# Five K chunks instead of six for a pairwise-product matmul, a last relayout through DRAM, and one layer norm a step sooner

## The chip, the cores and the metric

One core of one Trainium2 chip runs the kernel. The metric is the device time of one execution in microseconds (us); the median of three runs is given. Engines: PE is TensorE (matmuls; PEld its weight loads), DVE is VectorE, ACT is ScalarE, POOL is GpSimd, SP is SyncE, which only issues transfers here (SPq, ACTq: transfers issued by SP and ACT).

## What is computed

A DLRM tower over a batch of 2048 samples: 26 embedding tables are gathered, projected, normalised and mixed to 32 vectors of 128 per sample, a dense vector is projected to a 33rd, all pairwise inner products are taken, and an MLP follows.

```
x = layer_norm(dense_t @ Wd.T, gd, bd)
y = layer_norm(einsum('bnd,ed->bne', sparse_t, Ws), gs, bs)
y = layer_norm(einsum('bne,pn->bep', y, Wsi), gsi, bsi)
y = swapaxes(y, 1, 2)                        # 32 vectors of 128
T = concatenate([x[:, None, :], y], axis=1)  # 33 vectors
Z = einsum('bnd,bmd->bnm', T, T)
Zflat = Z[:, TRIL_I, TRIL_J]                 # 528 pairs
z = layer_norm(Zflat @ Wl.T, gl, bl)         # 512 wide, the first 384 are used
h = concatenate([z, r_dense_t], axis=1)
h = maximum(h @ W_top1 + b_top1, 0.0)
h = maximum(h @ W_top2 + b_top2, 0.0)
y = h @ W_top3
```

## The kernel before

The batch is cut into 16 tiles of 128 samples. Every engine walks the same list of steps, written out by hand: tile t has steps k = 0 to 7, and each step carries one chunk of 16 samples (s = 8t + k) through a pipeline: the projection (y0) of chunk s, the mixing (y1) of chunk s-1, the products (z) of chunk s-2. Later stages of earlier tiles are spread over the same steps. After tile 15 a drain of eight more steps (t = 16) and `last_tile` follow.

- **Gathers.** POOL issues 26 indirect transfers per tile (L381), each for 128 rows, into one of two buffers. PE transposes them in four batches (`embed_transposes`, L398): the first batch (eight gathers) of tile t+1 in step 6 of tile t, the others (six gathers each) in steps 0, 2 and 4 of tile t+1. ACT makes `emb_hi`, DVE `emb_lo` of each batch.
- **Step.** PE: y0 (L561), y1 (L572), then what `before_z` puts there, the 32 small matmuls of z (L499), then what `behind_z` puts there. ACT: y0sq and its root (L767, L771), y1sq (L777), root sd (L755), z_copy to `zt` (L733). DVE: y0s (L1017), the reduction (L1023), nbuf (L1002).
- **Relayout.** When a tile's last chunk is in `zt` (ACT, step 1 of the next tile), SP writes `zt` in four transfers to a scratch in DRAM (L354) and, once they have landed, reads it back in seven (L360) into `zs`, where the pairs lie along the partitions, as rows of K. These seven blocks are PAIR_PARTS: blocks of eight q by eight or sixteen p fill five chunks of 128 rows, and a sixth chunk has 66 rows (64 for the products with the constant and the dense vector, two for sums, which ACT places). ACT rounds `zs` to `zs_hi` in steps 4 and 5 (L744, chunks 0 to 2, then 3 to 5), DVE subtracts for `zs_lo` in steps 5 and 6 (L1043).
- **Wl.** `wl_matmul` (L439) multiplies with `wl_hi` and `wl_lo`, three passes of 512 columns a chunk: chunks 0 and 1 in step 6, 2 and 3 in step 7, 4 and 5 in step 0 of the tile after.
- **LN and MLP.** DVE takes the statistics in step 0 and the norm in step 1 (L868, L878), PE transposes in step 2 (L517), ACT (in the drain DVE) scales into `top_in`, PE runs top1 in steps 3 to 5 (L470), top2 in step 7 and step 0 (L478), top3 in step 1 (L487). ACT does the ReLUs of h1 (L711, step 6) and h2 (L718, step 0).
- **Last tile.** Its relayout doesn't go through DRAM: 28 transfers from `zt` to `zs` on the queues of POOL, SP and ACT (L301), with 128 bytes in a piece. Meanwhile PE does tile 14's top1, the dense part of tile 15's top1 (`last_dense`, L597) and tile 14's top2, then tile 15's Wl chunk by chunk (L607).

Of the kernel before, what the change touches and what calls it, by code (L numbers as in the profile page):

```python
# [12 lines left out]
P = 128  # L13
# [4 lines left out]
E = 128  # L18
# [18 lines left out]
EXTRA = 66  # L37
# [19 lines left out]
LAST_MOVES = [(part, j) for part in sorted(PAIR_PARTS, key=lambda part: part[3]) for j in range(QUAD)]  # L57
LAST_QUEUES = ["pool", "sp", "act", "pool", "sp", "pool", "sp"]
LAST_ON = {name: [m for i, m in enumerate(LAST_MOVES) if LAST_QUEUES[i % len(LAST_QUEUES)] == name]
           for name in ("sp", "act", "pool")}  # L60
LAST_COUNT = {name: [16 * sum(part[3] == cc for part, _ in moves) for cc in range(ZQ)] for name, moves in LAST_ON.items()}
# [22 lines left out]
def dlrm_tower(nc, rows, ids, row_offsets, dense, ws, mix, bs_row, gs_rows, wd, wl_pairs, wl_x, pick_p, pick_q, ident,  # L84
               cols, w1, w2, y):
    where, n_cols = columns()
    with ExitStack() as ctx:
# [35 lines left out]
        wl_extra = sb("wl_extra", [EXTRA, MAXD])  # L123
# [6 lines left out]
        fold_z = sb("fold_z", [P, PAIR_CHUNKS, EXTRA])  # L130
        fold_x = sb("fold_x", [PROJ, EXTRA])
# [32 lines left out]
        x_sums = sb("x_sums", [EXTRA, P])  # L164
# [61 lines left out]
        last_z_in = {name: [sem(f"last_z_{name}{cc}") for cc in range(ZQ)] for name in LAST_ON}  # L226
# [71 lines left out]
        def last_move(queue, moves, name):  # L298
            for (p0, n_p, q0, cc, row), j in moves:
                n_q = PAIR_Q if cc < PAIR_CHUNKS else 2  # L300
                queue.dma_start(zs[LAST % 2][row:row + n_p * n_q, cc, 32 * j:32 * j + 32],  # L301
                                zt[LAST % 2][32 * j + p0:32 * j + p0 + n_p, q0:q0 + n_q, :]
                                ).then_inc(last_z_in[name][cc], 16)
# [7 lines left out]
        def _(sp):  # L311
# [25 lines left out]
            def tile(it, b):  # L337
# [10 lines left out]
                if earlier(t - 1):  # L348
# [4 lines left out]
                    for j in range(QUAD):  # L353
                        sp.dma_start(scratch[1 - b][:, :, 32 * j:32 * j + 32], zt[1 - b][32 * j:32 * j + 32, :, :]  # L354
                                     ).then_inc(z_out[1 - b], 16)
                    sp.wait_ge(z_out[1 - b], (it + b) * (16 * QUAD))
                    for p0, n_p, q0, cc, row in PAIR_PARTS:
                        n_q = PAIR_Q if cc < PAIR_CHUNKS else 2
                        part = 0 if cc < ZS_PARTS[0][1] else 1
                        sp.dma_start(zs[1 - b][row:row + n_p * n_q, cc, :],  # L360
                                     scratch[1 - b][p0:p0 + n_p, q0:q0 + n_q, :]).then_inc(zs_in[1 - b][part], 16)
# [4 lines left out]
            last_move(sp, LAST_ON["sp"], "sp")  # L366
# [6 lines left out]
        def _(pool):  # L373
# [13 lines left out]
            last_move(pool, LAST_ON["pool"], "pool")  # L387
# [3 lines left out]
        def _(pe):  # L391
# [22 lines left out]
            def fold_matmul(k):  # L414
# [5 lines left out]
                for cc in range(2 * k, min(2 * k + 2, PAIR_CHUNKS)):  # L420
                    nc.tensor.matmul(p_out[0:EXTRA, :], fold_z[:, cc, :], wl_raw[:, cc, :], start=cc == 0, stop=False)
                if k == 2:
                    nc.tensor.matmul(p_out[0:EXTRA, :], fold_x[:], wlx_raw[:], start=False, stop=True
                                     ).then_inc(fold_mm, 1)

            def wl_matmul(t, k):
# [9 lines left out]
                for cc in WL_STEPS[k]:  # L436
                    n = P if cc < PAIR_CHUNKS else EXTRA
                    for z, w in ((zs_hi, wl_hi), (zs_hi, wl_lo), (zs_lo, wl_hi)):
                        last = nc.tensor.matmul(p_out[:], z[0:n, cc, :], w[0:n, cc, :],  # L439
# [64 lines left out]
            def before_z(it, b, k):  # L504

                t = tile_no(it, b)
                if k == 0 and exists(t - 2):
                    wl_matmul(t - 2, 2)
                if k in (6, 7) and earlier(t - 1):
                    wl_matmul(t - 1, k - 6)  # L510
                if isinstance(t, int) and t * CHUNKS + k in (6, 7, 8):
                    fold_matmul(t * CHUNKS + k - 6)
                if k == 2 and exists(t - 2):
# [19 lines left out]
            def behind_z(it, b, k):  # L533
# [14 lines left out]
                if k == 0 and exists(t - 3):  # L548
                    top2_matmul(t - 3, 1)

            def step(it, b, k):
# [30 lines left out]
                if not exists(t):  # L582
                    before_z(it, b, k)
                behind_z(it, b, k)
# [15 lines left out]
            def last_tile():  # L600
                top2_matmul(LAST - 1, 1)
                pe.wait_ge(zn_ready, LAST)
                for cc in range(ZQ):
                    n = P if cc < PAIR_CHUNKS else EXTRA
                    pe.wait_ge(last_lo_ready, cc + 1)
                    for z, w in ((zs_hi, wl_hi), (zs_hi, wl_lo), (zs_lo, wl_hi)):
                        last = nc.tensor.matmul(p_out[:], z[0:n, cc, :], w[0:n, cc, :],  # L607
# [45 lines left out]
        def _(act):  # L653
# [17 lines left out]
            def x_sum_copy(t):  # L671
# [3 lines left out]
                nc.scalar.activation(x_sums[CONST_ROW:EXTRA, :], p_out[CONST_ROW:EXTRA, 0:P], ACT.Identity,  # L675
                                     bias=c("one", 0, CONST_ROW, EXTRA)).then_inc(sx_ready, 1)

            def x_sum_place(t, b):
# [3 lines left out]
                nc.scalar.copy(zs[b][CONST_ROW:EXTRA, ZQ - 1, :], x_sums[CONST_ROW:EXTRA, :]).then_inc(sums_placed, 1)  # L682
# [482 lines left out]
```

## Time and profile before

| | |
|---|---|
| median of three runs | 585.93 us (584.61, 585.93, 587.72) |
| the profiled execution's own time | 583.63 us |
| its span, first to last instruction | 581.8 us |
| granted TensorE clock, mean | 0.994 |
| busy: PE, ACT, DVE, POOL | 91%, 75%, 73%, 69% |

Busy time is each engine's own; the shares say who works most, not who ends last. The chain of work that ended last, followed back through the releases, gives PE 55%, POOL 18%, ACT 10% and DVE 8% of the span.

### The profile page before, as it was taken

Reading aid. Unit: us, or ns where it says so; the run is one execution under the profiler, and the core shown is the slowest. Engines: PE = TensorE matmul, PEld = TensorE weight load, DVE = VectorE, ACT = ScalarE, POOL = GpSimd, SP = SyncE. Lnnn points to the kernel's source line nnn. Section 1 sums busy time; section 2 is a strip of 40 time slices with the busy share of each in tenths; the row PEclk is TensorE's granted clock in tenths of the full one; section 3 lists DMA queues with packets and bytes.
Section 4 is the critical chain, followed back from the end, with each engine's and each line's share of the span. In section 5 each row is a group of like instructions: output and inputs, shape, how many; then the busy total and the mean of one; then the engine's idle time right before and its main releaser. Section 6 shows DMA issues by size and latency. Waiting matters only on the chain.

```text
span 581.8 us, 19617 instructions
## 1 busy us (share of the span) xinstructions
PE 527.6 (91%) x7518; PEld 455.8 (78%) x7518; DVE 425.4 (73%) x1108; ACT 438.6 (75%) x1879; POOL 404.3 (69%) x432
## 2 busy tenths in 40 slices
PE   1679789999999999999999999999999999999987
PEld 0565677888788887888888788888888798888875
DVE  4487878777687877877787878777787777778632
ACT  1397788878787888878788887878788887878631
POOL 5777777777777777777777777777777777772040
PEclk9999989999999999999999999999999999999998
DMA  6311414233141423214141423314142322313010
GB/s 221 115 29 28 90 49 80 57 64 76 27 94 47 82 56 66 73 35 85 46 92 47 81 58 64 77 28 92 47 88 52 67 71 42 77 38 76 10 26 1
DMA packets 102534, 37.12 MB, mean 64 GB/s; under 512 B 79936, under 2 KB 95369, under 8 KB 102186
## 3 DMA queue, kind: packets, MB, share of 16 engines
q1 hardware_dynamic: 88243, 22.02, 17.0%
q0 software_dynamic: 13696, 13.81, 10.8%
q8 instruction: 60, 0.98, 0.7%
q14 instruction: 31, 0.25, 0.1%
q10 hardware_dynamic: 504, 0.06, 0.1%
HBM read 27.11 MB, written 8.36 MB: 61 GB/s over the span
## 4 chain that ended last, share of the span: by engine, by line
PE 55%; POOL 18%; ACT 10%; DVE 8%; issue 8%; DMA 1%; SPq 0%; DVEq 0%; ACTq 0%
POOL emb L381 18%; PE p_mlp L470 10%; PE p_y L572 9%; PE p_out L439 9%; PE p_y L561 7%; PE p_z L499 7%; PE p_mlp L478 5%; PE p_emb L398 3%; ACT top_in L796 2%; ACT y0sq L767 2%; DVE nbuf L1002 2%; ACT emb_hi L658 2%; DVE y0s L1017 2%; DVE zn_sb L878 1%; DVE v_sb L1023 1%
## 5 line engine op out<-in xcount | busy, mean ns | idle before, releaser
L381 POOL DMA_INDIRECT emb<-in_rows,idx_sb x416 | 397.6, 956 | 129.7 <-issue 126.5
L767 ACT ACTIVATE y0sq<-p_y 104x128 f32<-104x128 f32 x512 | 134.6, 286 | 14.4 <-PE p_y L561 13.5
L572 PE MATMUL p_y<-mix_sb,y0s 105*128 105x128 f32 x1024 | 139.0, 279 | 1.0 <-DVE y0s L1017 0.7
L572 PEld LDWEIGHTS p_y<-mix_sb,y0s 105*128 105x128 f32 x1024 | 126.7, 193 | 5.0 <-DVE y0s L1017 4.7
L767 ACT ACTIVATION_READ_ACCUMULATOR y0sq<-p_y 104x1 f32 x512 | 111.3, 218 | 0.0
L1002 DVE SCALAR_TENSOR_TENSOR nbuf<-p_y,gs_out,r_sb 128x512 f32<-128x512 f32 x128 | 96.2, 752 | 4.5
L1017 DVE TENSOR_TENSOR y0s<-p_y,r_sb 104x512 f32<-104x512 f32 x128 | 88.5, 691 | 4.5
L499 PEld LDWEIGHTS p_z<-nbuf 128*32 128x32 f32 x4096 | 44.6, 110 | 57.3 <-DVE nbuf L1002 38.9
L1000 DVE RECIPROCAL r_sb<-sd_sb 128x16 f32<-128x16 f32 x128 | 32.2, 251 | 76.4 <-ACT sd_sb L755 74.2
L1023 DVE TENSOR_REDUCE v_sb<-y1sq 128x16 f32<-128x512 f32 x128 | 86.4, 675 | 1.5 <-ACT y1sq L777 1.5
L777 ACT ACTIVATE y1sq<-p_y,gs_out 128x512 f32<-128x512 f32 x128 | 85.6, 669 | 2.1 <-PE p_y L572 2.1
L733 ACT COPY zt<-p_z 128x136 f32<-128x136 f32 x128 | 51.2, 400 | 47.4 <-PE p_z L499 43.0
L470 PE MATMUL p_mlp<-top_in,w_sb 128*128 128x128 f32 x600 | 85.1, 282 | 1.1 <-DVE top_in L1032 1.1
L561 PE MATMUL p_y<-ws_hi,emb_hi 128*104 128x256 f32 x256 | 83.2, 325 | 1.6 <-DVE emb_lo L885 1.6
L499 PE MATMUL p_z<-nbuf 128*32 128x34 f32 x4096 | 59.1, 198 | 23.3 <-DVE nbuf L1002 22.0
L470 PEld LDWEIGHTS p_mlp<-top_in,w_sb 128*128 128x128 f32 x600 | 73.6, 191 | 5.5 <-issue 2.9
L561 PE MATMUL p_y<-ws_hi,emb_lo 128*104 128x256 f32 x256 | 72.5, 283 | 0.0
L561 PE MATMUL p_y<-ws_lo,emb_hi 128*104 128x256 f32 x256 | 72.5, 283 | 0.0
L755 ACT ACTIVATE sd_sb<-v_sb,eps_sb 128x16 f32<-128x16 f32 x128 | 40.9, 320 | 21.3 <-DVE v_sb L1023 18.3
L1014 DVE RECIPROCAL r_sb<-sd_sb 104x4 f32<-104x4 f32 x128 | 22.6, 176 | 35.1 <-ACT sd_sb L771 32.4
L561 PEld LDWEIGHTS p_y<-ws_hi,emb_hi 128*104 128x104 f32 x256 | 44.0, 172 | 4.2 <-issue 1.9
L561 PEld LDWEIGHTS p_y<-ws_lo,emb_hi 128*104 128x104 f32 x256 | 44.1, 172 | 0.0
(136 smaller groups left out, 752.7 us busy)
## 6 DMA issues: line engine op xcount, KB each, us to landing
z_pairs<-zt SPq DMA_DIRECT2D x60, 136.0 KB
emb<-in_rows,idx_sb POOLq DMA_INDIRECT x416, 2.4
zs<-z_pairs SPq DMA_DIRECT2D x60, 64.0 KB
dense_x<-in_dense SPq DMA_DIRECT2D x16, 128.0 KB
top_in<-in_dense SPq DMA_DIRECT2D x15, 128.0 KB, 2.1
zs<-z_pairs SPq DMA_DIRECT2D x45, 32.0 KB
wl_raw<-in_wl_pairs SPq DMA_DIRECT2D x1, 1280.0 KB, 6.0
w_sb<-in_w SPq DMA_DIRECT2D x1, 1280.0 KB, 9.2
```

Of the source, the lines that this page charges most:

```text
L381: nc.gpsimd.indirect_dma_start(emb[b][:, i, h, :], None, rows, bass.IndirectOffsetOnAxis(ap=idx[:, b, blk:blk + 1], axis=0),).then_inc(row ...
L439: last = nc.tensor.matmul(p_out[:], z[0:n, cc, :], w[0:n, cc, :], start=cc == 0 and z is zs_hi and w is wl_hi, stop=cc == ZQ - 1 and z is ...
L470: last = nc.tensor.matmul(p_mlp[:, mo * P:(mo + 1) * P], w1_sb[:, kc, mo * P:(mo + 1) * P], top_in[:, kc, :], start=kc == 0, stop=kc == ZK ...
L499: last = nc.tensor.matmul(p_z[32 * j:32 * j + 32, g * ZCOLS:(g + 1) * ZCOLS], nbuf[m][:, slot, 0:PROJ], nbuf[m][:, slot, :], start=True, s ...
L561: last = nc.tensor.matmul(p_y0[k % 2][0:ROWS, g2 * 256:(g2 + 1) * 256], x[:, ROWS * g:ROWS * (g + 1)], w[:].rearrange("p h e -> p (h e)"), ...
L572: last = nc.tensor.matmul(p_y1[m][:, g * P:(g + 1) * P], y0s[m][:, g, :], mix_sb[:].rearrange("r j p -> r (j p)"), start=True, stop=True)
L733: nc.scalar.copy(zt[bz][:, :, GPC * kz:GPC * (kz + 1)].rearrange("p q g -> p g q"), p_z[:, 0:GPC * ZCOLS].rearrange("p (g q) -> p g q", g= ...
L767: last = nc.scalar.activation(y0sq[:, m, g, :], p_y0[m][0:ROWS, g * E:(g + 1) * E], ACT.Square, accum_out=ss[:, m, g:g + 1])
L777: nc.scalar.activation(y1sq[:].rearrange("e s p -> e (s p)"), p_y1[m][:], ACT.Square, scale=gs_out[:]).then_inc(sq_ready, 1)
L1002: nc.vector.scalar_tensor_tensor(nbuf[m][:, :, 0:PROJ], p_y1[m][:].rearrange("e (s p) -> e s p", p=PROJ), gs_out[:], r1[:].unsqueeze(2).to ...
L1017: nc.vector.tensor_tensor(y0s[m][0:ROWS], p_y0[m][0:ROWS].rearrange("r (g e) -> r g e", e=E), r0[:, m, :].unsqueeze(2).to_broadcast([ROWS, ...
L1023: nc.vector.reduce_sum(v1[:], y1sq[:], axis=AX_X).then_inc(v1_ready, 1)
```

## The change

1. The pairs are cut in blocks of four q instead of eight (PAIR_Q = 4): the products of pairs fill 4.5 chunks of 128 rows instead of 5. Rows 64 to 127 of the fifth chunk hold the two sum rows (64, 65) and 62 rows for 31 of the 32 vectors; because the vectors are centred over the 32, the last one is the negative sum of the others and is folded into the weights (`fold_s`, `fold_gx`). Wl has five chunks; the third step of `wl_matmul` has one chunk instead of two. A tile's read-back is nine transfers instead of seven, 64 to 128 rows each.
2. The last tile's relayout goes through the scratch: SP and POOL write two quarters each, all three queues wait for all four writes, then SP reads four blocks, POOL three, ACT two. ACT's part stands in its own instruction order.
3. Tile 14's third Wl step moves from step 0 of the drain to step 7 of tile 15, with the LN statistics behind it on DVE; the norm goes to step 0, the transposes (now into `p_emb`) too, the scaling into `top_in` to step 1.

```
-PAIR_Q = 8
+PAIR_Q = 4
 PAIR_CHUNKS = 5
-PAIR_PARTS = [(0, 16, 0, 0, 0), (16, 16, 0, 1, 0), (8, 16, 8, 2, 0), (24, 8, 8, 3, 0), (24, 8, 24, 3, 64),
-              (16, 16, 16, 4, 0)]
-ZQ = PAIR_CHUNKS + 1
-PAIR_PARTS.append((0, PROJ, PROJ, PAIR_CHUNKS, 0))
+PAIR_PARTS = [(0, 32, 0, 0, 0), (4, 28, 4, 1, 0), (28, 4, 28, 1, 112), (8, 24, 8, 2, 0), (24, 8, 24, 2, 96),
+              (12, 20, 12, 3, 0), (20, 12, 20, 3, 80), (16, 16, 16, 4, 0)]
+ZQ = PAIR_CHUNKS
+KEPT = PROJ - 1
+X_ROW = CONST_ROW + 2
+PAIR_PARTS.append((0, KEPT, PROJ, ZQ - 1, X_ROW))
-WL_STEPS = {0: (0, 1), 1: (2, 3), 2: (4, 5)}
+WL_STEPS = {0: (0, 1), 1: (2, 3), 2: (4,)}
+LAST_READS = {"sp": (0, 2, 4, 7), "pool": (1, 5, 8), "act": (3, 6)}
...
+        def pair_read(queue, b, i):
+            p0, n_p, q0, cc, row = PAIR_PARTS[i]
+            n_q = PAIR_Q if i < len(PAIR_PARTS) - 1 else 2
+            return queue.dma_start(zs[b][row:row + n_p * n_q, cc, :], scratch[b][p0:p0 + n_p, q0:q0 + n_q, :])
+        def last_reads(queue, name):
+            queue.wait_ge(last_z_out_sp, 32)
+            queue.wait_ge(last_z_out_pool, 32)
+            for i in LAST_READS[name]:
+                pair_read(queue, LAST % 2, i).then_inc(last_z_in[name][PAIR_PARTS[i][3]], 16)
+        def pair_write(queue, b, j):
+            return queue.dma_start(scratch[b][:, :, 32 * j:32 * j + 32], zt[b][32 * j:32 * j + 32, :, :])
...
# SP, behind the loop (POOL the same with j in (2, 3)):
-            last_move(sp, LAST_ON["sp"], "sp")
+            for j in (0, 1):
+                pair_write(sp, LAST % 2, j).then_inc(last_z_out_sp, 16)
+            last_reads(sp, "sp")
...
# PE, before_z:
-                if k == 0 and exists(t - 2):
+                if k == 0 and exists(t - 2) and exists(t):
                     wl_matmul(t - 2, 2)
+                if k == 7 and is_last(t):
+                    wl_matmul(t - 1, 2)
# PE, step, behind z and before_z:
+                if k == 0 and is_last(t - 1):
+                    top2_matmul(t - 3, 1)
+                    pe.wait_ge(zn_ready, LAST)
+                    for kc in range(ZK):
+                        last = nc.tensor.transpose(p_emb[:, kc * P:(kc + 1) * P], zn[:, kc * P:(kc + 1) * P],
+                                                   ident_sb[:])
+                    last.then_inc(z_tp, 1)
+                if k == 1 and is_last(t - 1):
+                    pe.wait_ge(y_ready, LAST - 1)
# ACT, step:
-                if k == 1 and exists(t - 2):
+                if k == (1 if exists(t) else 0) and exists(t - 2):
...
                 if k == 1 and is_last(t - 1):
-                    y_copy(t - 3)
+                    h2_relu(t - 3)
                 if is_chunk(s - 2):
                     z_copy(it, b, k)
                 if k == 1 and is_last(t - 1):
-                    act.wait_ge(zt_ready, TILES * CHUNKS)
-                    last_move(act, LAST_ON["act"], "act")
+                    y_copy(t - 3)
+                    last_reads(act, "act")
# DVE, step:
-                if k == 0 and exists(t - 2):
+                if k == 0 and exists(t - 2) and exists(t):
                     out_statistics(t - 2)
-                if k == 1 and exists(t - 2):
+                if k == 1 and exists(t - 2) and exists(t):
                     out_norm(t - 2)
-                if k == 2 and is_last(t - 1):
+                if k == 7 and is_last(t):
+                    out_statistics(t - 1)
+                if k == 0 and is_last(t - 1):
+                    out_norm(t - 2)
+                if k == 1 and is_last(t - 1):
                     dve.wait_ge(z_tp, LAST)
```

The preparation of the weights (`fold_gains`, `fold_matmul`, `wl_extra`) writes the same products in the new places: five small DVE operations for the constant row become one, three subtractions and one scaling are added, and the fold matmuls have 128 output rows instead of 66.

## Rows read from the trace of the kernel before

**Rows 1.** The page: costliest group, and the chain by engine.
```profile
PE 55%; POOL 18%; ACT 10%; DVE 8%; issue 8%; DMA 1%; SPq 0%; DVEq 0%; ACTq 0%
...
L381 POOL DMA_INDIRECT emb<-in_rows,idx_sb x416 | 397.6, 956 | 129.7 <-issue 126.5
```

**Rows 2.** Timeline of POOL, three gathers: start us, us, what, [idle before].
```profile
143.43 0.94 POOL L381 DMA_INDIRECT emb<-in_rows,idx_sb  x1 [0.30 <-issue]
...
504.31 0.95 POOL L381 DMA_INDIRECT emb<-in_rows,idx_sb  x1 [0.30 <-issue]
...
526.78 0.94 POOL L381 DMA_INDIRECT emb<-in_rows,idx_sb  x1 [0.30 <-issue]
```

**Rows 3.** Timeline of PE, transposes of gathered rows.
```profile
147.39 0.33 PE L398 MATMUL p_emb<-ident_sb,emb 128*128 128x128 f32 x1 [0.65 <-DMA emb<-in_rows,idx_sb]
...
511.52 0.66 PE L398 MATMUL p_emb<-ident_sb,emb 128*128 128x128 f32 x4
...
535.31 0.55 PE L398 MATMUL p_emb<-ident_sb,emb 128*128 128x128 f32 x3
```

**Rows 4.** Busy by stretch: us; PE, PEld, DVE, ACT, POOL; PE clock; DMA share, GB/s.
```profile
147.70:511.90 364.20, 350.26 (x5159) 307.25 (x5158) 280.79 (x713) 296.74 (x1285) 276.13 (x290) 1.00 0.30 64
```

**Rows 5.** Who waited for whom, 0 to 147.7 us: total, times, longest.
```profile
PEld p_emb L398 <- DMA emb<-in_rows,idx_sb: 7.2, 7, 2.4
```

**Rows 6.** Landing times of the gathers issued at 143.43 and at 504.31.
```profile
DMA to landing us min/median/max: 3.9/3.9/3.9
...
DMA to landing us min/median/max: 2.3/2.3/2.3
```

**Rows 7.** The chain of waits in tile 10: Wl in steps 7 and 0.
```profile
347.72 1.41 PE p_out L439 x6
...
352.21 1.41 PE p_out L439 x6
```

**Rows 8.** Timeline of ACT: ReLU of h2 (tile 10) and h1 (drain).
```profile
355.41 0.62 ACT L718 ACTIVATE h_sb<-p_mlp,col_sb 128x128 f32<-128x128 f32 x2 [0.82 <-PE p_mlp L478]
...
562.01 1.14 ACT L711 ACTIVATE h_sb<-p_mlp,col_sb 128x128 f32<-128x128 f32 x4 [6.31 <-PE p_mlp L470]
```

**Rows 9.** Timeline of all engines at 213.4 us.
```profile
213.41 0.55 DVE L1043 TENSOR_TENSOR zs_lo<-zs,zs_hi 128x384 fp32r<-128x384 f32 x1
...
213.63 1.34 POOL L381 DMA_INDIRECT emb<-in_rows,idx_sb  x1 [0.30 <-issue]
```

**Rows 10.** Timeline of SP in tile 10: scratch writes, then reads.
```profile
359.06 3.07 SPq L354 DMA_DIRECT2D z_pairs<-zt  x4
364.69 4.54 SPq L360 DMA_DIRECT2D zs<-z_pairs  x7
```

**Rows 11.** Transfers that write zs, from issue to landing.
```profile
DMA to landing us min/median/max: 1.8/2.0/3.2
```

**Rows 12.** Timeline of ACT in tile 10: first part of zs_hi.
```profile
370.90 0.51 ACT L744 CAST zs_hi<-zs 128x384 fp32r<-128x384 f32 x1
```

**Rows 13.** The chain of waits in the drain.
```profile
550.29 1.60 PE p_out L439 x6
...
556.14 1.06 DVE top_in L1032 x3
...
557.25 4.73 PE p_mlp L470 x40
561.98 1.79 PE p_y L597 x16
...
565.55 4.22 PE p_out L607 x18
```

**Rows 14.** Timeline of the last relayout's issues on SP and ACT.
```profile
555.73 7.64 SPq L301 DMA_DIRECT2D zs<-zt  x12
...
555.74 3.25 ACTq L301 DMA_DIRECT2D zs<-zt  x4
```

**Rows 15.** Transfers that write zs: POOL's direct ones, ns min/median/max.
```profile
L301 POOL DMA_DIRECT2D zs<-zt x12: 564/635/672, 556.0 to 561.9; - x12
```

More of the change, by code:

```diff
@@ L163, in dlrm_tower @@
         xn = sb("xn_sb", [P, E])
-        x_sums = sb("x_sums", [EXTRA, P])
+        x_sums = sb("x_sums", [X_ROW, P])
         x_t = [sb(f"x_t{b}", [P, P]) for b in range(2)]
@@ L225, in dlrm_tower @@
         z_out = [sem(f"z_out{b}") for b in range(2)]
-        last_z_in = {name: [sem(f"last_z_{name}{cc}") for cc in range(ZQ)] for name in LAST_ON}
+        last_z_out_sp = sem("last_z_out_sp")
+        last_z_out_pool = sem("last_z_out_pool")
+        last_z_in = {name: [sem(f"last_z_{name}{cc}") for cc in range(ZQ)] for name in LAST_READS}
         last_hi_ready = sem("last_hi_ready")
@@ L353, in tile @@
                     for j in range(QUAD):
-                        sp.dma_start(scratch[1 - b][:, :, 32 * j:32 * j + 32], zt[1 - b][32 * j:32 * j + 32, :, :]
-                                     ).then_inc(z_out[1 - b], 16)
+                        pair_write(sp, 1 - b, j).then_inc(z_out[1 - b], 16)
                     sp.wait_ge(z_out[1 - b], (it + b) * (16 * QUAD))
-                    for p0, n_p, q0, cc, row in PAIR_PARTS:
-                        n_q = PAIR_Q if cc < PAIR_CHUNKS else 2
+                    for i, (_, _, _, cc, _) in enumerate(PAIR_PARTS):
                         part = 0 if cc < ZS_PARTS[0][1] else 1
-                        sp.dma_start(zs[1 - b][row:row + n_p * n_q, cc, :],
-                                     scratch[1 - b][p0:p0 + n_p, q0:q0 + n_q, :]).then_inc(zs_in[1 - b][part], 16)
+                        pair_read(sp, 1 - b, i).then_inc(zs_in[1 - b][part], 16)
             for t in range(TILES + 1):
@@ L365, in _ @@
             sp.wait_ge(zt_ready, TILES * CHUNKS)
-            last_move(sp, LAST_ON["sp"], "sp")
+            for part in range(2):
+                sp.wait_ge(zs_in[LAST % 2][part], (TILES // 2 - 1) * (16 * ZS_READS[part]))
+            for j in (0, 1):
+                pair_write(sp, LAST % 2, j).then_inc(last_z_out_sp, 16)
+            last_reads(sp, "sp")
             sp.wait_ge(y_ready, TILES)
@@ L386, in _ @@
             pool.wait_ge(zt_ready, TILES * CHUNKS)
-            last_move(pool, LAST_ON["pool"], "pool")
+            for part in range(2):
+                pool.wait_ge(zs_in[LAST % 2][part], (TILES // 2 - 1) * (16 * ZS_READS[part]))
+            for j in (2, 3):
+                pair_write(pool, LAST % 2, j).then_inc(last_z_out_pool, 16)
+            last_reads(pool, "pool")
         @block.tensor
@@ L547, in behind_z @@
                     top2_matmul(t - 2, 0)
-                if k == 0 and exists(t - 3):
+                if k == 0 and exists(t - 3) and exists(t):
                     top2_matmul(t - 3, 1)
@@ L818, in last_tile @@
                 for cc in range(ZQ):
-                    for name in LAST_ON:
+                    for name in LAST_READS:
                         if LAST_COUNT[name][cc]:
```

90 lines of the change are left out of this document (42 added, 48 removed).

## The prediction, made before the changed kernel was run

> **What bounds the kernel now.** I read the page first, then the chain of waits, then the timelines. By busy share PE leads with 91%, but POOL, which issues the 416 row gathers, has a line of its own: 397.6 us busy and 126.5 us of "issue" idle [rows 1], together 524 us, in which it waits for nobody but once. POOL holds 18% of the chain [rows 1]. So two rates run side by side.
> The gather stream: number 111 (from 0; the eighth of tile 4, the last that its first batch of transposes needs) starts at 143.43, number 397 (the eighth of tile 15) at 504.31, the last, 415, at 526.78 [rows 2]. That is 360.9 us for 11 tiles, 32.8 us a tile. An undisturbed gather takes 0.94 + 0.30 = 1.248 us from start to start, 26 of them 32.46 us; the rest, 3.8 us over the 304 gathers from 111 on, is in stretched ones.
> PE: at tile 4's first batch it still waits for the gather (0.65 us, start 147.39); tile 15's first batch starts at 511.52 without a wait [rows 3]. That is 364.1 us for 11 tiles, 33.1 us a tile, 350.3 of 364.2 us busy at a granted clock of 1.00 [rows 4]. PE's weight loads waited for gathers 7 times, all before 147.7 [rows 5]. So the first quarter is bound by gathers, the rest by PE's order, with short stretches over ACT and DVE. PE's distance behind the gathers is small: number 397 lands 2.3 us after its start [rows 6], at 506.6, and the last of the four transposes starts at about 511.8, **5.2 us later**. That is the room which a faster PE finds.
>
> **The change, part by part.**
> *The sixth chunk.* In the chain six passes of 128 rows take 1.41 us, and so do three of 128 with three of 66 [rows 7]: rows of K are free, and the chunk costs three passes, 0.70 us a tile, all in step 0. Behind them on PE stands top2 and behind that ACT's ReLU of h2, for which ACT idled 0.82 us [rows 8]; ACT's sd and y0sq, and DVE's nbuf, are queued behind it, so the 0.70 passes through. Before 147.4 it buys nothing (gathers bind). From tile 4's first batch to tile 15's lie 11 such steps: 7.7 us. PE would need 33.1 - 0.7 = 32.4 us a tile.
> *What of it the gathers leave.* PE can't pass number 397's landing. With the stream as it is: 5.2 us. The landing can take 3.9 instead of 2.3 us, as for number 111 [rows 6] (SP's dense loads go out in the same step): 3.6 us. On the other side, stretched gathers coincide with DVE's zs_lo: DVE runs it from 213.41 to 213.96, and the gather of 213.63 takes 1.34 instead of 0.94 [rows 9]; all fourteen gathers over 1.0 us after tile 4 start inside such a zs_lo. Its second half shrinks from 384 to 256 columns, and once PE waits for gathers the two no longer drift across each other: the longer PE waits, the earlier zs_lo lies against the next gather, so a stretch moves them out of collision. If all 3.8 us went, PE's full 7.7 would count. Bounds 3.6 and 7.7; I take half the stretches gone, less half of the longer landing: 5.2 + 1.9 - 0.8 = **6.3 us**. The later batches of tile 15 have room too (the last gather lands at 529.1, its transposes start at 535.31 [rows 3]), so step 0 of tile 15 gives its **0.7 us** more.
> *Other halves.* zs_hi and zs_lo lose 128 columns once a tile (about 0.13 us on ACT and DVE, in steps where PE binds): nothing. Setup (folded weights, memsets, fold matmuls 128 wide at the same 512 columns) changes by tenths before the first tiles and lies under the gathers: nothing; uncovered it would be at most 0.5 us either way.
> *Nine reads instead of seven on SP.* The first part of zs needs five reads, not three. In tile 10 they start at 364.69, 4.54/7 = 0.65 us each [rows 10], so the fifth starts at 367.3 and lands 2.0 (median) to 3.2 us (longest) later [rows 11], at 369.3 to 370.5; ACT's zs_hi comes at 370.90 [rows 12]. Hidden by 0.4 to 1.6 us. Without that cover ACT waits there, the copy to emb_hi and sd queue behind it, and DVE's nbuf behind those. The ninth read lands by 373, four tenths of a step before it is wanted; SP's next loads wait for PE's step 5 anyway.
> *Drain, LN a step sooner.* Now six Wl passes (1.60 us, three of them tile 14's sixth chunk) stand in step 0 of the drain, then top2, ReLU, nbuf, LN, transposes, top_in, and top1 starts at 557.25 [rows 13]. After: one chunk (0.70) runs at the end of step 7, the statistics (0.9) go ahead of the next nbuf and push it by 0.6; the last chunk's y1 ends 0.7 later, its y1sq and reduction at 551.6, the norm at 552.3, the last nbuf at 553.4, top_in's 1.06 behind it, and top1 starts at 554.6: 2.6 us sooner. The last zt copy ends at 554.4, not 555.7. PE then has top1 4.73, dense 1.79 and top2 (sixteen passes like dense, 1.79) [rows 13] and could start tile 15's Wl at 562.9, with 15 passes in 3.5 instead of 18 in 4.2 us. If nothing else bound, that is 2.6 + 0.7 = 3.3 us (3.1 with PE's hand-overs).
> *Drain, last relayout.* Now: 28 moves on three queues, SP's last issue ending at 563.4 [rows 14], all under PE's 8.3 us; Wl hardly waits. After: two writes on SP and two on POOL, each 1,088 pieces of 128 bytes; ACT waits for all four in its own order, issues two reads (3.25/4 = 0.8 each [rows 14]), and only then does ReLU of h1 (1.14 [rows 8]), which top2 (1.8) needs. So Wl starts at z_out + 4.5 us, z_out being the landing of the last write, or at 562.9. Four writes on SP alone take from 359.06 to 364.69, 5.6 us [rows 10]. From 554.4 two queues should need 5.3: z_out 559.7, Wl at 564.2. POOL's part is not in the trace: its direct moves of 128 and of 64 pieces take 0.56 to 0.67 us [rows 15], so a write costs between 0.6 and 0.57 x 1088/128 = 4.8 us: z_out from 559.7 to 554.7 + 9.6 + 1.8 = 566.1, Wl from 564.2 to 570.6. As 64 pieces cost what 128 do, I take a value nearer the low end, about 2 us a write: z_out 560.8, Wl at 565.3 and its end at 568.8 instead of 569.8: **1.0 us** gained. Bounds: 3.1 gained, 4.3 lost.
> The Trainium skill (DMA: Bandwidth & Descriptors, Anatomy of one DMA) gives a copy about 2.0 us plus bytes at 436 GB/s and calls descriptor generation small; for 136 KB that is an estimate of 2.3 us, z_out would be 558.1, and the drain would gain the full 3.1. The same page (Why small descriptors are slow) speaks against the change: short pieces cost extra toward HBM, not between SBUF and SBUF. The row of four writes at 5.6 us bears out the second more than the first.
> **Sum:** 6.3 + 0.7 + 1.0 = 8.0 us off the profiled execution's 583.63 (span 581.8): 575.6. The median of the runs shown is 585.93, 2.3 above it; there the forecast is **577.9 us**.
>
> **Rivals.**
> 1. *PE stays the bound* (0.17): stretches vanish, landings stay at 2.3, POOL writes quickly: 7.7 + 0.7 + 3.1 = 11.5, 574.4 us. For it: PE's new 32.4 us a tile against the undisturbed 32.46. Against: landings like the 3.9.
> 2. *POOL's writes are late* (0.20): 4.8 us each, 6.3 + 0.7 - 4.3 = 2.7 gained, 583.2; with 3.5 us each about 5 gained, 580.9. For it: a gather of 128 rows takes 0.94 us.
> 3. *The reads come late in every tile* (0.08): the fifth lands 1.5 us later than I have it, ACT's wait eats the 0.7, and only the drain's 1 us is left: 585.
> 4. *The last relayout turns it slower* (0.05): if POOL pays the gather's 0.94/128 = 7.3 ns for each piece, a write takes 8 us, z_out is 572.5, Wl starts at 577, and 10.7 are lost against 7.0 gained: 589.6. It decides from 6.1 us a write (z_out 568.7) on. Against: its direct moves show at most 4.4 ns a piece.
> By the Trainium skill (Perfetto Trace Analysis, DMA Instruction — SWDGE) a POOL row ends when its descriptors are written, so POOL's rows after will show this price directly.
> My forecast (gathers bind, the drain gives back part) has 0.50, its own range 575 to 581.
>
> **Numbers.** A difference of 0.5% (2.9 us) is about what a measurement here can tell from none. The range: 574.2 (all bounds good) to 582.8 (3.6 + 0.7 - 1.2 gained); the far end of rival 2, and 3 and 4, stay out, about 2 in 10. Faster than 583.0: 0.50 + 0.17 + 0.16 + 0.02 = 0.85; within: 0.10; slower: 0.05.
>
> **What would show it.** PE waits for gathers in most tiles, where now it does in none after 147.4; a tile takes 32.5 to 32.8 us; the last gather starts at 523 to 527; the 66-row passes are gone; in the drain ACT idles for the four writes and PE for ReLU of h1, 1 to 3 us, and POOL's two writes take about 2 us each. I am wrong if PE has no such waits, if ACT's zs_hi waits for reads, or if a write on POOL takes over 4 us.

## The result, and the profile of the changed kernel

The changed kernel took 583.42 us (median of 12 runs, 580.6 to 586.03), the kernel before beside it 587.83 (12 runs): ratio **0.9933** [0.9913, 0.9954], 3.9 us less, where 8.0 were forecast. In a later group it had 0.9958 [0.9936, 0.9981]. Its profiled execution, 580.6 us with a span of 578.8, is 3.0 us below that of before. It is the shortest of its twelve, so what made the median execution 2.8 us longer is in no profile here. Two executions that took 1,207 us (c1) and 2,734 us (the kernel before, beside e3, e8, e9 and e10) are left out of the ratios.

The page first: the chain, as in [rows 1], and ScalarE's split of zs in the table of waits (us in total, times, longest).

```profile
PE 38%; POOL 31%; issue 12%; ACT 7%; DVE 5%; DMA 5%; SPq 2%; ACTq 0%; DVEq 0%
L394 POOL DMA_INDIRECT emb<-in_rows,idx_sb x416 | 397.1, 955 | 130.1 <-issue 126.5
```
```profile
ACT zs_hi L770 <- DMA zs<-z_pairs: 16.3, 18, 2.1
ACT zs_hi L848 <- DMA zs<-z_pairs: 3.2, 1, 3.2
```

POOL's stream is what it was. New are the waits: 18 of the 30 splits of the main loop wait for a read, where none did before [rows 12].

The transposes of the gathered rows (timeline, PE), against [rows 3]:

```profile
246.99 0.33 PE L415 MATMUL p_emb<-ident_sb,emb 128*128 128x128 f32 x1 [0.69 <-DMA emb<-in_rows,idx_sb]
...
507.80 0.66 PE L415 MATMUL p_emb<-ident_sb,emb 128*128 128x128 f32 x4
...
531.00 0.55 PE L415 MATMUL p_emb<-ident_sb,emb 128*128 128x128 f32 x3
```

Tile 15's first batch stands 3.7 us sooner, its last 4.3 us sooner. After tile 4, PE waits for a gather once (0.69 us). The gathers themselves came no sooner: numbers 111 and 397 (timeline of POOL) start 1.4 us later and 0.04 us sooner than in [rows 2].

```profile
144.82 0.94 POOL L394 DMA_INDIRECT emb<-in_rows,idx_sb  x1 [0.30 <-issue]
...
504.27 0.94 POOL L394 DMA_INDIRECT emb<-in_rows,idx_sb  x1 [0.30 <-issue]
```

From one tile's first batch of transposes to the next tile's, tile 4 takes 33.8 us, about as before, and most later ones take 32.4 us, but those from 245.75 to 312.24 take 33.2 each, that from 442.05 takes 33.4. One of these, by the timelines of SP's queue and of ScalarE (one fence each) and by the chain in order of time (start, us, what):

```profile
291.87 3.34 SPq L315 DMA_DIRECT2D z_pairs<-zt  x4
299.26 6.63 SPq L305 DMA_DIRECT2D zs<-z_pairs  x9
```
```profile
305.15 0.51 ACT L770 CAST zs_hi<-zs 128x384 fp32r<-128x384 f32 x1 [2.13 <-DMA zs<-z_pairs]
305.57 0.47 ACT L683 CAST emb_hi<-p_emb 128x384 fp32r<-128x384 f32 x1
```
```profile
301.49 0.77 SPq L305
...
302.30 2.82 DMA zs<-z_pairs
...
305.15 0.02 ACT zs_hi L770
...
305.57 0.47 ACT emb_hi L683
306.04 0.21 ACT sd_sb L781
...
306.56 0.76 DVE nbuf L1032
...
307.37 0.46 PE p_z L514 x32
```

The nine reads take 6.63 us, 0.74 each; in [rows 10] seven took 0.65 each. The fifth starts at 301.49, and ScalarE has waited 2.13 us when it lands. Behind its split stand emb_hi and sd, behind these nbuf, and PE's z of that step comes late.

The drain: the chain from the last zt copy to the end of Wl, then PE's own rows, and the granted clock by stretch (busy time of PE, PEld, DVE, ACT, POOL, clock, share and rate of the transfers). They answer to [rows 13, 14].

```profile
549.65 0.40 ACT zt L759
...
550.34 0.82 POOL z_pairs L315
551.16 5.30 DMA z_pairs<-zt
...
556.55 1.36 ACTq L305
...
557.93 0.76 ACTq L305
...
558.74 0.15 ACT h_sb L737
...
559.94 3.78 PE p_mlp L493 x16
563.72 4.48 PE p_out L632 x15
```
```profile
550.19 4.73 PE L485 MATMUL p_mlp<-top_in,w_sb 128*128 128x128 f32 x40 [0.61 <-ACT y_rows L750]
559.94 3.78 PE L493 MATMUL p_mlp<-h_sb,w_sb 128*128 128x128 f32 x16 [3.23 <-ACT h_sb L737]
```
```profile
555.00:557.00 2.00, 1.71 (x16) 1.52 (x14) 0.00 (x0) 0.00 (x0) 0.00 (x0) 1.00 0.23 59
557.00:559.00 2.00, 0.00 (x0) 0.00 (x0) 0.00 (x0) 0.26 (x1) 1.16 (x2) 0.97 0.30 94
559.00:561.00 2.00, 1.06 (x5) 1.06 (x6) 0.87 (x4) 1.76 (x8) 1.26 (x1) 0.50 0.20 53
561.00:563.00 2.00, 2.00 (x11) 2.00 (x11) 0.12 (x1) 0.00 (x0) 0.00 (x0) 0.50 0.11 14
563.00:565.00 2.00, 2.00 (x8) 1.71 (x7) 0.29 (x1) 0.82 (x3) 0.00 (x0) 0.50 0.01 4
```

Top1 of tile 14 starts 7.1 us sooner than in [rows 13], 4.3 of it from the loop. POOL's write costs POOL 0.82 us, and yet the writes land at 556.5, 6.4 us after the last zt. ScalarE waits for them, issues its two reads (2.1 us), and only then comes the ReLU. PE has stood idle for 3.2 us, its granted clock falls from 1.00 to 0.50, and the sixteen passes that took 1.79 us take 3.78.

### The profile page after: what moved, and what is told of

The parts are those of the page before. It is cut to its first block, busy times and chain, and to the rows that moved or that the text cites. A ratio compares the mean times of both kernels' runs of the same rounds, so it can differ in the third digit from the quotient of the medians.

```text
span 578.8 us, 19533 instructions
## 1 busy us (share of the span) xinstructions
PE 519.6 (90%) x7470; PEld 449.2 (78%) x7470; DVE 422.3 (73%) x1103; ACT 436.0 (75%) x1878; POOL 401.5 (69%) x425
## 4 chain that ended last, share of the span: by engine, by line
PE 38%; POOL 31%; issue 12%; ACT 7%; DVE 5%; DMA 5%; SPq 2%; ACTq 0%; DVEq 0%
POOL emb L394 31%; PE p_y L589 7%; PE p_mlp L485 6%; PE p_out L454 6%; PE p_y L578 5%; PE p_z L514 5%; PE p_mlp L493 4%; DMA z_pairs<-zt 3%; PE p_emb L415 2%; ACT y0sq L793 2%; ACT top_in L822 1%; DVE nbuf L1032 1%; ACT emb_hi L683 1%; SPq L305 1%; DMA zs<-z_pairs 1%
## 5 line engine op out<-in xcount | busy, mean ns | idle before, releaser
L514 PEld LDWEIGHTS p_z<-nbuf 128*32 128x32 f32 x4096 | 44.7, 110 | 60.2 <-DVE nbuf L1032 45.3
L1030 DVE RECIPROCAL r_sb<-sd_sb 128x16 f32<-128x16 f32 x128 | 32.2, 251 | 78.0 <-ACT sd_sb L781 71.5
L759 ACT COPY zt<-p_z 128x136 f32<-128x136 f32 x128 | 51.0, 399 | 32.4 <-PE p_z L514 30.8
L415 PE MATMUL p_emb<-ident_sb,emb 128*128 128x128 f32 x208 | 39.4, 297 | 5.6 <-DMA emb<-in_rows,idx_sb 5.4
```

The lines of the kernel that those rows point to most:

```text
L415: last = nc.tensor.transpose(p_emb[:, (i - lo) * P:(i - lo + 1) * P], emb[b][:, i, :, :].rearrange("p h d -> p (h d)"), ident_sb[:])
L514: last = nc.tensor.matmul(p_z[32 * j:32 * j + 32, g * ZCOLS:(g + 1) * ZCOLS], nbuf[m][:, slot, 0:PROJ], nbuf[m][:, slot, :], start=True, s ...
L759: nc.scalar.copy(zt[bz][:, :, GPC * kz:GPC * (kz + 1)].rearrange("p q g -> p g q"), p_z[:, 0:GPC * ZCOLS].rearrange("p (g q) -> p g q", g= ...
```

## The experiments

Ratios are to the kernel before on the same chip. "Loop" is the start of tile 15's last transposes in the profile (535.3 before, 531.0 changed), "drain" the stretch from there to the end of the span (46.5 and 47.8), "relayout" that from the start of the last zt copy to the start of the last split (9.3 and 14.3). Drains come from one profile each and differ for the same code: the kernel before has 46.5 and, in e8, 48.3 us; the changed drain has 45.7 us in e1 and 48.3 in e9 and e10. Runs were made in four groups, each on its own chip with its own executions of the kernel before: e1, e2, e4, e7; e3, e8, e9, e10; c1, e5, e12, e14; f1 to f4.

**Late reads and gathers in the main loop.** One edit of the split's halves, one of the number of reads, one of the number of gathers:

```diff
-ZS_PARTS = [(0, 3), (3, ZQ)]
+ZS_PARTS = [(0, 2), (2, ZQ)]                                       # e1
-for i, (_, _, _, cc, _) in enumerate(PAIR_PARTS):
+LOOP_PARTS = [(0, 32, 4 * cc, cc, 0) for cc in range(4)] + PAIR_PARTS[-2:]
+for i, (_, _, _, cc, _) in enumerate(LOOP_PARTS):                  # e9, e10
-for i in range(BLOCKS):
+for i in range(BLOCKS - (1 if t >= 2 else 0)):                     # e7, e10; e8 on the kernel before
```

> The changed kernel, with the first half of the split made of chunks 0 and 1 (three reads) and the second of chunks 2 to 4 (six reads), where it was 0 to 2 (five reads) and 3 to 4 (four). Theory R (the reads come late): in the changed kernel's trace 18 of 30 ScalarE splits wait for a read, 16.3 us in all, and two tiles of 33.3 us stand among tiles of 32.4; the third read lands about 1.5 us ahead of the fifth, so the waits fall to under 6 us, both long tiles shorten to about 32.4, and the time falls by 1.0 to 2.5 us against the changed kernel (583.4, so 581 to 582.4). Theory P (PE's own work sets the tile, and the waits of ScalarE are room it has): the waits fall all the same and the time moves by under 0.5 us.

Measured: 0.9926 [0.9903, 0.9950], not to be told from the changed kernel. The waits fell only from 16.3 to 12.2 us: they moved to the second half, whose reads end when they did. The sum of these waits says little by itself, though: c1 below, the changed kernel once more, has 7.9 us of them and a loop as long (530.69).

> The changed kernel with 24 gathers a tile instead of 26 from tile 2 on (the two of block 12 are left out, their rows stay those of tiles 0 and 1, so the output is of other rows). Theory G (the forecast's: POOL's gather stream holds the main loop once PE's work per tile is less): the main loop shortens by 3 us or more, 580 or less, and PE has no waits for gathers. Theory P (PE and the chain through ScalarE set the tile in the changed kernel, the stream only in tiles 4 and 7, where PE waits 0.75 and 0.69 us): 1 to 1.5 us less at most (582 to 583).

Measured: 0.9884 [0.9848, 0.9921], 2.9 us below 0.9933, with intervals that overlap. Both theories are half right. Its undisturbed tiles take 32.2 to 32.4 us, so the stream of 32.46 costs only a tenth or two in each; tile 4 takes 32.5 instead of 33.8. But one tile takes 36.3 us, for a late read and what follows:

```profile
462.00:470.00 8.00, 6.21 (x95) 5.58 (x82) 4.16 (x10) 4.88 (x20) 6.07 (x7) 0.91 0.25 56
470.00:474.56 4.56, 4.56 (x56) 3.98 (x54) 2.58 (x7) 2.28 (x12) 0.00 (x0) 0.78 0.24 65
```

ScalarE waited 2.84 us for a read there, PE 1.79 us for nbuf, and the granted clock went down after it. The same happened in one tile of e4 below (36.1 us, a wait of 2.79 us), and in none of the other eight profiles with nine reads on SP.

> The changed kernel, with six reads a tile in the main loop instead of nine: the three chunks made of two pieces are read as one piece each (pairs of other components, so the output is another), the last tile's relayout as it is. SP's issue of the reads falls from 6.6 us to about 4.4, as short as before the change. Theory R (late reads take 2 to 3 us of the expected gain): ScalarE's waits for reads fall from 16 us to under 4, the tiles of 33.2 to 33.4 us shorten to 32.4, ratio to the kernel before 0.988 to 0.991 where the change had 0.9933. Theory G (the gather stream of 32.5 us a tile takes back what the reads give): the waits go, the tiles stay as the stream has them, and the ratio stays within 0.001 of 0.993.

Measured: **0.9852** [0.9820, 0.9883], 4.7 us below the changed kernel. That is more than either theory had. One wait of 0.39 us is left of ScalarE's eighteen. PE now waits for gathers in the batches from 259.4, 276.7 and 407.1 (1.28, 0.63 and 0.56 us): some of the waits that the forecast expected come when the reads are in time. The one profile doesn't show where the 4.7 us lie. Tile 15's first batch starts at 505.62 instead of 507.80, but tile 4's had started 2.0 us sooner as well, at 145.16, so the eleven tiles take 360.5 us, where the changed kernel took 360.7.

> Both limits taken off: six reads a tile and 24 gathers from tile 2 on. With 24 gathers alone the changed kernel had ratio 0.9884. If the two limits add up, every tile takes 32.2 to 32.4 us, and the ratio is 0.983 to 0.986, that is the 574 to 576 us of the forecast's first rival on its scale. If late reads are only room that PE has anyway, 0.988 again.

Measured: **0.9791** [0.9762, 0.9820], 574.91 us. That is below the range of both theories. From tile 4 on all tiles take 32.2 to 32.5 us. The two limits add up: 8.3 us below the changed kernel, where e7 and e9 had 2.9 and 4.7.

> The kernel before with 24 gathers a tile instead of 26 from tile 2 on. Its tiles of 33.0 to 33.2 us are PE's own by the forecast, with gathers that wait for PE. Theory P: nothing beyond 1 us (ratio 0.998 to 1.000), so that the gathers hold only the changed kernel. Theory D (the gathers disturb all tiles of both kernels, by sharing the transfers' and VectorE's time, not by holding PE): as much as in the changed kernel, 0.995.

Measured: 0.9976 [0.9952, 1.0000], between the theories. The gathers held the kernel before by about 1.4 us, hardly clear of nothing, and the changed one by 2.9 (3.6 with six reads, e10 against e9); that the second is more is likely, not shown.

> The changed kernel with a full output: halves of the split made of chunks 0, 1 and 2 to 4, and the last two of the nine reads issued by ScalarE at the end of step 3, where it waits for reads otherwise; SP issues seven (about 5.1 us). Six reads a tile instead of nine gave ratio 0.9852. Theory R (what those gave came from reads that land in time): ScalarE's waits for reads fall from 16 us to under 6, ratio 0.988 to 0.991. Rival: ScalarE's own 1.4 us of issue in each tile delay what PE waits for, and it is no better than the changed kernel, 0.993 to 0.998.

```diff
+ACT_READS = (7, 8)
+if k == 3 and earlier(t - 1):
+    act.wait_ge(z_out[1 - b], (it + b) * (16 * QUAD))
+    for i in ACT_READS:
+        pair_read(act, 1 - b, i).then_inc(zs_in[1 - b][1], 16)
```

Measured: 0.9911 [0.9881, 0.9940], beside 0.9958 of the changed kernel (the control c1 below): 2.8 us, with intervals that just overlap; theory R's figure, not the rival's. ScalarE's waits in the loop fall to 3.1 us, and tile 15's last transposes start at 528.65. With this edit in f3 and f4 below they start at 529.87 and 532.25.

**The drain.** Direct moves in place of the scratch (e2), ScalarE's reads later (e4), the layer norm alone (e3):

> The changed kernel, with the last relayout made again by direct moves from zt to zs on three queues (36 of them, since there are nine pieces by four rows, in the old pattern of seven), the layer norm of tile 14 still a step sooner. Theory S (the scratch's round trip and ScalarE's stop behind it cost the drain 3 us: PE waits 3.2 us for the ReLU of h1 and its granted clock halves): the last chunk lands at about 562, PE does not wait for that ReLU, its clock stays above 0.8 up to the last Wl, and the time is 2 to 4 us below the changed kernel (579.4 to 581.4). Theory N (the last chunk sets the end, and the direct moves' issue of about 10 us on SP and POOL is as long as the round trip): within 1 us of the changed kernel, with a wait for the last chunk of the same length.

```diff
-for i in LAST_READS[name]:
-    pair_read(queue, LAST % 2, i).then_inc(last_z_in[name][PAIR_PARTS[i][3]], 16)
+for i, j in LAST_READS[name]:           # 9 pieces x 4 rows, over three queues in the old pattern
+    queue.dma_start(zs[LAST % 2][row:row + n_p * n_q, cc, 32 * j:32 * j + 32],
+                    zt[LAST % 2][32 * j + p0:32 * j + p0 + n_p, q0:q0 + n_q, :])
```

Measured: 0.9944 [0.9923, 0.9965]; theory S fell and theory N held. The PE wait for the ReLU went, but the relayout is as long: 14.6 us. SP's queue shows why:

```profile
551.00 7.92 POOL L314 DMA_DIRECT2D zs<-zt  x14 [23.99 <-ACT zt L755]
559.40 2.56 POOL L314 DMA_DIRECT2D zs<-zt  x2 [0.48 <-issue]
550.74 12.24 SPq L314 DMA_DIRECT2D zs<-zt  x15
550.74 4.23 ACTq L314 DMA_DIRECT2D zs<-zt  x5
```

Fifteen moves on SP at 0.82 us, where twelve took 0.64 each in [rows 14]. PE waits 2.4 and 0.9 us for chunks instead.

> The changed kernel, with ScalarE's two reads of the last relayout issued behind the ReLU of h1 of tile 14 and not ahead of it. Theory S (ScalarE's stop is what costs): the wait of 3.2 us of PE for that ReLU goes, the second half of tile 14's top layers starts at about 557 at a granted clock above 0.8, and takes about 1.8 us instead of 3.8; the reads are issued 0.6 us later. PE then waits for the last relayout's chunks instead, but the end comes 1 to 2 us sooner (581.4 to 582.4). Theory C (the last chunk's landing sets the end, not the clock): the end moves by under 0.7 us, later if anything, since the reads are later.

Measured: 0.9951 [0.9927, 0.9976], nothing gained, as theory C had it. PE's wait of 3.2 us and the fall of the clock behind it are gone (1.00 up to 571), its drain is 46.2 us, but PE waits 1.2 and 1.5 us for splits. Its loop lost 3 us in the tile named above.

> The kernel before with the one part of the change that moves the layer norm of tile 14 a step sooner; six chunks and direct moves stay. The forecast's term for this part was 2.6 + 0.7 us: the two waits of PE of about 1.1 and 0.7 us in steps 0 to 2 after the last tile go, and the last zt is ready some 2 us sooner. Theory L: 2 to 3 us less (0.995 to 0.997). Theory 0 (the direct moves of SP and POOL set the end, and PE only waits for them longer): under 1 us (0.999).

Measured: **0.9933** [0.9910, 0.9955], 3.9 us: one part alone gives as much as the whole change, and more than theory L had. In the profile 1.4 of the 3.5 us that the drain is shorter are the last top1's clock, which fell in the kernel before. Drain 43.0 us, relayout 10.0, clock 1.00 throughout; zt's last copy comes 19.4 us after the transposes, where it was 20.0.

**What the layer norm's place is worth, by the length of the relayout.** The control and the corners that were missing. The last relayout of 24 moves (e12, f2) has six whole pieces, of pairs of other components; the kernel before has 28 moves, not the 24 that some expectations give it; "old" is tile 14's layer norm where it was.

> The changed kernel itself once more, beside the others of this group, to compare them with it on one chip. All theories: ratio to the kernel before 0.991 to 0.996.

> The five chunks alone: direct moves in the last relayout (36 of them, of nine pieces), the layer norm of tile 14 at its old place. Theory D (the main loop gains 4 us up to the last tile, and the last relayout of nine pieces gives 3 us or more of it back): ratio 0.998 to 1.001, and in its trace the last tile's fourth transposes start at about 531 where the kernel before had 535.3, while the stretch from there to the end is 3 us or more longer than the 46.5 us of the kernel before. Theory M (the main loop's gain in the one profile was luck, and the loop is as long as before): those transposes start at 534 or later.

> The changed kernel with a last relayout by 24 direct moves: six pieces (pairs of other components, so the output is another) by four rows, the number that the kernel before has; the main loop keeps its nine reads. With the same moves, the layer norm a step sooner and six chunks the ratio was 0.9933; with 36 moves and five chunks 0.9944. Theory D (the pieces of the last relayout eat the loop's gain): last split at about 560.5 instead of 564, stretch from the fourth transposes to the end about 43 us instead of 47.8, ratio 0.985 to 0.989. Theory M: 0.993 again.

> The changed kernel (five chunks, last relayout through the scratch) with the layer norm of tile 14 at its old place. Theory B (with five chunks the last relayout sets the end, so the layer norm sooner moves nothing there and only leaves PE idle at the halved clock): no slower than the changed kernel, ratio 0.990 to 0.995; in the trace the last split comes 13.9 us after the last zt as before, 2 us later than in the changed kernel at most. Theory L (the layer norm sooner is worth its 2.6 us wherever it stands): 0.998 to 1.000.

> The kernel with a last relayout of 24 direct moves (output of other pairs), which with the layer norm sooner had ratio 0.9838, now with the layer norm at its old place. Theory B: here the relayout lands ahead of PE, PE's order sets the end, and the layer norm sooner is worth 2 to 4 us as it was with six chunks (0.9933 alone): so now 0.988 to 0.991. Rival (the layer norm's place is worth nothing with five chunks in any drain): 0.984.

| last relayout | layer norm old | layer norm sooner | relayout | drain old / sooner |
|---|---|---|---|---|
| 28 moves, six chunks | 1 | 0.9933 (e3) | 9.3 / 10.0 | 46.5 / 43.0 |
| 24 moves, five chunks | 0.9888 (f2) | 0.9838 (e12) | 9.3 / 9.9 | 45.3 / 42.7 |
| 36 moves, five chunks | 0.9901 (e5) | 0.9944 (e2) | 14.5 / 14.6 | 47.4 / 49.0 |
| scratch, five chunks | 0.9900 (f1) | 0.9933, 0.9958 (changed, c1) | 14.5 / 14.3 | 48.6 / 47.8 |

Intervals are about 0.002 to 0.0035 to either side, all rows but the first compare runs of different groups, and the changed kernel itself moved by 0.0025 between two. Down the columns, the scratch is worth nothing against the 36 direct moves, and the five chunks alone (e5) did at least as well as the whole change. In e5 the last transposes start at 530.23, in f1 at 531.21, in c1 at 530.69, in f2 at 531.75: the loop's gain of about 4 to 5 us (e3, with six chunks, has 536.29) was no chance of one profile, so theory M fell. But e5 was better than theory D had it (0.998 or more), and so was e12 (0.9838). Theory B fits all corners: with a relayout of 9 to 10 us the layer norm sooner is worth 0.7% (e3, clear of noise) and 0.5% (f2 to e12, intervals overlap); with one of more than 14 us it gives nothing, and the three comparisons have it 0.3 to 0.6% slower (c1 against f1 with intervals that don't touch, the others overlap). With 24 moves the queues are done early (timelines of e12),

```profile
549.75 6.20 POOL L315 DMA_DIRECT2D zs<-zt  x10 [23.74 <-ACT zt L756]
549.48 7.64 SPq L315 DMA_DIRECT2D zs<-zt  x10
549.48 3.47 ACTq L315 DMA_DIRECT2D zs<-zt  x4
```
```profile
558.91 0.30 ACT L846 CAST zs_hi<-zs 128x128 fp32r<-128x128 f32 x1 [1.42 <-DMA zs<-zt]
```

the last split is at 558.91, and PE has no wait over 0.25 us between top1 and the end of Wl. In the changed kernel the last split is at 563.98, and PE is idle for 3.2 us up to 559.94.

**Two full versions.**

> A full output: five chunks, 36 direct moves, layer norm at its old place (0.9901 so far), and in the main loop the last two of nine reads issued by ScalarE with the split in halves of chunks 0, 1 and 2 to 4 (0.9911 with the scratch and the layer norm sooner, where the changed kernel beside it had 0.9958). If the two gains add: 0.985 to 0.988. If the first was chance in its group: 0.990 to 0.993.

Measured: 0.9863 [0.9827, 0.9899], as if the gains add; the interval overlaps that of e5.

> A full output: the reads of ScalarE in the loop, the layer norm sooner, and 36 direct moves spread as 14 on POOL, 13 on SP and 9 on ScalarE, of which five ahead of the ReLU of h1 and four behind it. Theory B says the relayout sets the end, so what shortens it pays: last split at about 561.5 instead of 564.9 from a last zt at 550, ratio 0.983 to 0.987. Rival: the moves' transfers and not their issue set the landing, and it is 0.990 to 0.993.

```diff
-LAST_QUEUES = ["pool", "sp", "act", "pool", "sp", "pool", "sp"]
+LAST_QUEUES = ["pool", "sp", "act", "pool", "sp", "pool", "sp", "act"]
+if k == 6 and is_last(t - 1):
+    last_reads(act, "act", 5)           # the first five ahead of h1's ReLU, the rest here
```

Measured: **0.9833** [0.9801, 0.9865], 576.85 us: it beats the kernel before by 1.7%, and the changed one by 1.0 to 1.3%. From f3 it is not clear of noise, so what the new spread of the moves adds is not shown by itself. Relayout 12.3 us, drain 43.2, though its loop was no better than that of others (532.25). The queues, in their timelines:

```profile
551.60 9.36 POOL L315 DMA_DIRECT2D zs<-zt  x14 [26.47 <-ACT zt L757]
551.33 10.18 SPq L315 DMA_DIRECT2D zs<-zt  x13
551.34 4.07 ACTq L315 DMA_DIRECT2D zs<-zt  x5
556.24 0.82 ACTq L315 DMA_DIRECT2D zs<-zt  x1
557.09 2.29 ACTq L315 DMA_DIRECT2D zs<-zt  x3
```

ScalarE is done with its part early, SP's thirteen issues end at 561.5, and PE waits for splits only 0.59 and 0.46 us.

## Why the prediction was right and wrong

The direction was right, the size was not: half of the forecast, and the median lies above the range. Two steps failed, the cover of the reads in the loop (3) and the last relayout in the drain (5); a third term, the quicker gather stream, didn't come in the profile (2). Of the 5.0 us missing there, 2.7 are the loop's and 2.3 the drain's. By its steps:

1. *The sixth chunk gives 0.70 us a tile.* Right: undisturbed tiles take 32.4 us instead of 33.0 to 33.2, and 32.2 to 32.4 where gathers and reads don't hold them.
2. *What of it the gathers leave: 6.3 and 0.7.* In the profile 3.7 and 0.6 came. The 6.3 was 5.2 for PE's distance behind number 397, plus 1.9 for a quicker stream, less 0.8. The 1.9 failed in this profile: stretched gathers fell from fourteen to eight, worth 1.4 us from number 111 to 397, but number 111 itself started 1.4 us later, for a reason that no run shows. PE's first batch, 7.2 us behind number 397 before, now stands 3.5 us behind it, where 2.8 was forecast; in c1 it stands 2.0 us behind. So of the 2.6 us that are missing 1.9 are the stream's and 0.7 PE's, and measured by c1 PE had about 1.5 us left to catch up. Gathers were the near bound, as forecast, but PE waited for them in two tiles, not in most; even with reads in time that stayed so (after tile 4, e9 in three tiles, e14 in one, f3 and f4 in none). The price of the gathers by e7 and e10 is 2.9 and 3.6 us.
3. *Nine reads on SP, "hidden by 0.4 to 1.6 us".* This step failed: 18 of 30 splits waited, up to 2.13 us. I took the 0.65 us of the seven reads and one tile's round trip of 5.6 us. The new reads take 0.74 each, the four writes 6.1 to 7.5 us up to the first read (5.3 to 7.5 before). Most of the waits cost nothing, since tiles with waits of up to 1.2 us still took 32.4; the three tiles of 33.2 to 33.4 lost 2.6 us, and one of them waits for a gather too. By the medians six reads are worth 4.7 us (e9, clear of noise), two of nine on ScalarE 2.8 us (e14). That late reads cost the usual execution more than the profiled one, perhaps by tiles of 36 us as in e4 and e7, is argued and not shown. So rival 3, which had 0.08, was the right mechanism in a part of the tiles, not in all.
4. *The layer norm a step sooner, 2.6 us.* The times on the way were right: top1 2.8 us nearer, the last zt 1.35 us. With the last relayout as the end, the forecast's sum still counted the 1.3 us by which the last zt is sooner. That it would count there was wrong. It counts where PE's order sets the end (e3, e12: 2.9 to 3.9 us), and not with a relayout of 14.3 us, which the same change made out of 9.3.
5. *The last relayout.* The writes landed 6.4 us after the last zt, as forecast, but by luck: POOL's write cost it 0.82 us, not 2, and the landing took that much longer. The term "Wl at z_out + 4.5" failed, and this is the step that turned the drain's gain into a loss. From the last zt to the end of Wl I had 14.4 us, and 18.2 were measured. Of the 3.7 more, 2.0 are the sixteen passes of top2 and 1.0 the fifteen of Wl at the halved clock, 0.7 ScalarE's two reads (2.3 us up to the ReLU instead of 1.6). 1.4 came back: the last top1 took 2.85 us at clock 1.00, where before 4.20 lay partly at 0.50. Net, the drain lost 1.3 us where 1.0 was to be gained: 4.3 - 1.3 = 3.0, the difference of the profiles. The clock's 3.0 us are this execution's: in e1, with the same drain, it didn't fall, and the drain took 45.7 us. From the last zt to the end of Wl e1 took 15.8 us, 1.4 more than forecast.
6. *Rivals.* PE as the bound (574.4) needed both limits gone; e10 gave 574.9, with a last relayout still of 13.3 us. POOL's slow writes and the last relayout through them (2 and 4) did not happen: a write took POOL 0.82 us. The Trainium skill (DMA: Bandwidth & Descriptors, Anatomy of one DMA) calls descriptor generation small, which that row bears out; its other rule that I weighed (Why small descriptors are slow), that short pieces toward HBM cost extra, agrees with 5.3 us from the end of POOL's first write to the landing.

What stays open: why the layer norm sooner costs time, and not nothing, with the long relayout. PE's idle time and the clock behind it are the candidate. In e5 (layer norm old) and e2 (sooner) the relayout is as long and the last split at the same time (564.92 and 564.93), but the clock falls in different places:

```profile
552.32 7.63 PE L481 MATMUL p_mlp<-top_in,w_sb 128*128 128x128 f32 x40 [1.14 <-DVE top_in L1047]
```
```profile
563.71 0.50 PE L628 MATMUL p_out<-wl_hi,zs_hi 128*128 128x512 f32 x1 [2.44 <-DVE zs_lo L1091]
```

In e5 it is at 0.50 from 552 to 558, under tile 14's top1 (7.63 us instead of 4.73), while the moves were still under way; in e2 it is at 0.50 from 566 to 574, behind that wait of 2.44 us, under the last top layers. That is one profile each. Against it, f1's profile shows two stretches at the halved clock and a drain 0.8 us longer than the changed kernel's, against its times, and e1 had the same wait of 3.23 us as the changed kernel and kept its clock:

```profile
561.80 2.05 PE L493 MATMUL p_mlp<-h_sb,w_sb 128*128 128x128 f32 x16 [3.23 <-ACT h_sb L737]
```
```profile
561.00:563.00 2.00, 1.20 (x10) 1.20 (x11) 0.97 (x4) 1.61 (x7) 1.26 (x1) 1.00 0.15 43
```

Its drain took 45.7 us, the changed kernel's 47.8.

## What to carry to other kernels

A denser layout has a price in pieces. Count the transfers that it takes in each place before counting the passes that it saves: here one chunk fewer saved 0.7 us a tile on PE, and nine pieces instead of seven (28 moves to 36 in the drain) took a part of it back, on queues whose issue had cost nothing before. Know, too, how far away the next bound stands: PE could gain about 5 us here before it met the gathers. Times of single executions at the end of a kernel say little while the clock falls in some and not in others. And work moved ahead at the end of a kernel pays only if what it waits for is not the end itself: try such a part alone and with the others, since it gained 3.9 us in one company here and nothing in another.

## What the hardware showed unexpectedly

- The price of one issue was not the same for all transfers: SP's reads 0.65 us (seven a tile) and 0.74 (nine); direct moves 0.64 (before), 0.70 (e3), 0.76 (e12) and 0.82 (e2, e5). On POOL a direct write of 1,088 short pieces took 0.82 us, a read up to 1.26, the last two direct moves of e2 1.28 each.
- The granted clock halves after short idle times of PE, in some executions and not in others: after 3.2 us in the changed kernel, 3.3 in c1 and 3.4 in e10, not after 3.2 in e1, 3.3 in e7 and 2.9 in e14; after 1.1 us in e8 (0.61 and 0.54 from 556 to 560), not at the same place in the kernel before; after 1.8 us in the loop of e7. A late read and such a fall together made a tile of 32.4 us into one of 36.3.
- The writes' round trip was not constant: 5.3 to 7.5 us up to the first read in the kernel before, 6.1 to 7.5 in the changed kernel, up to 8.2 in e7 and e9. The longest ones of the changed kernel begin at 160.98 (7.49 us), 291.87 (7.39) and 454.91 (7.51), and the same tiles have 7.49, 7.12 and 6.66 in the kernel before and 7.40, 7.36 and 8.15 in e7. But in c1, the changed kernel again, they have 6.15, 6.77 and 6.03, so the place alone doesn't set it. One packet of queue 8, instructions of 16 KB, came during each of these twelve, the short ones too, and c1 has a round trip of 6.95 us without one. The cause stays open. The changed kernel's third long one, and the packet in its stretch (packets, MB, share):

```profile
454.91 3.41 SPq L315 DMA_DIRECT2D z_pairs<-zt  x4
```
```profile
q8 instruction: 1, 0.02, 0.7%
```
